# Expert routing in six batches instead of five, the last of one pair, and another order in the drain rounds

## What was changed

The batches close behind pairs 5, 11, 16, 20, 23 and 24 in place of 5, 11, 17, 22 and 24. In tiles they are 12, 12, 10, 8, 6 and 2, where they were 12, 12, 12, 10 and 4. The counts and places of the batches are now due in rounds 8, 14, 19, 23, 26 and 27 (before: 8, 14, 20, 25, 27). In rounds 26 and 27 TensorE counts ahead of the transposes and the gate product of pair u-2, and VectorE places right behind the choice. Since the counts of round 26 then lie in `p_g` when the transposes of pair 24 come, those wait until VectorE has read them. The wait of `counted` in the late rounds is on the logits of the pair before.

```diff
-ROUTED = (5, 11, 17, 22, NU - 1)
+ROUTED = (5, 11, 16, 20, 23, NU - 1)
...
                     if batch(u + 1, 3):
                         pe.wait_ge(v_cn, batch(u + 1, 3)[0] + 1)
+                    if u + 2 > NU and batch(u + 2, 3):
+                        pe.wait_ge(v_cn, batch(u + 2, 3)[0] + 1)
...
-                    if u - 2 < NU:
+                    if u <= NU:
                         pe.wait_ge(a_xt, u - 1)
                     else:
-                        pe.wait_ge(v_l, NU)
+                        pe.wait_ge(v_l, u - 2)
...
+                    if u > NU:
+                        counted(u)
                     if 0 <= u - 2 < NU:
                         turned(u - 2)
...
-                    counted(u)
+                    if u <= NU:
+                        counted(u)
                     if 0 <= u - 2 < NU:
                         gated(u - 2)
...
                     chosen(u)
+                    if u > NU:
+                        placed(u)
...
-                    placed(u)
+                    if u <= NU:
+                        placed(u)
```

## The program it belongs to

```python
xn = _layernorm(x)
x = x + gnn(xn, ...) + mix(xn, ...)              # rotation by m, attention
# feed-forward on h = _layernorm(x)
logits = h @ gate_w + gate_b
probs = softmax(logits)
idx = argmax(probs)
prb = probs[idx]
one_hot = jax.nn.one_hot(idx, E)
pos = (cumsum(one_hot, axis=0) * one_hot).sum(-1) - 1
kept = pos < C                                    # C = 977 rows for each expert
buf = zeros((E, C, D)).at[idx, pos_safe].set(h, mode='drop')
hmid = relu(einsum('ecd,edf->ecf', buf, w1) + b1)
ybuf = einsum('ecf,efd->ecd', hmid, w2) + b2
y = ybuf[idx, min(pos, C - 1)] * (prb * kept)
x = x + y
```

## Where the time went without the edit

| | |
|---|---|
| time, median of 3 | 2324.58 us (2324.19 to 2325.62) |
| profiled execution, its time | 2325.25 us |
| its span in the trace | 2323.5 us |
| TensorE / VectorE / ScalarE / GpSimd busy | 86% / 64% / 49% / 32% |
| interval between the additions of a pair's second tile (L1426), round without batch work | 19.74 us |
| the same, round that ends with the choice and count of batch 2 (1687.73 to 1708.30 us) | 20.57 us |
| TensorE idle until the first transpose of the experts (L1666) at 1855.96 us | 39.27 us |
| granted clock from 1785 to 1806 us, 1806 to 1822 us, 1822 to 1846 us | 0.84, 0.55, 0.50 |
| issues of L1168 in the 25 us behind 1809 us | 14 |

### Its profile

The page is one execution under the profiler, slowest core; times in us unless marked ns, Lnnn a source line. Parts: engine busy times, 40 slices in busy tenths (PEclk is TensorE's granted clock), DMA queues, the critical chain, the costliest instruction groups (busy, mean ns, idle before and its releaser), DMA issues. The chain is left out here.

```text
span 2323.5 us, 41475 instructions
## 1 busy us (share of the span) xinstructions
PE 1998.3 (86%) x13758; PEld 1329.7 (57%) x13758; DVE 1496.9 (64%) x3637; ACT 1130.3 (49%) x2943; POOL 745.7 (32%) x815
## 2 busy tenths in 40 slices
PE   1768888875289999999997999999999199999997
PEld 0222333332179999999996455555555166666665
DVE  5898888883178888888886455556564224444333
ACT  1545666657256666666663555555554022222221
POOL 1101111110067676767674000303030333323321
PEclk8888999998789999999998999999999599999998
DMA  2000000001130000000001011212120322223200
GB/s 86 25 21 23 28 27 28 30 21 67 79 140 0 0 0 0 0 0 0 0 0 38 26 54 54 72 52 74 54 78 28 94 96 86 79 96 102 93 26 7
DMA packets 69318, 103.90 MB, mean 45 GB/s; under 512 B 15559, under 2 KB 58252, under 8 KB 68438
## 3 DMA queue, kind: packets, MB, share of 16 engines
q1 hardware_dynamic: 48531, 71.97, 9.4%
q0 software_dynamic: 20672, 30.38, 4.6%
HBM read 57.48 MB, written 49.98 MB: 46 GB/s over the span
## 5 line engine op out<-in xcount | busy, mean ns | idle before, releaser
L994 ACT ACTIVATE st_F<-st_ps_s 125x512 f32<-125x512 f32 x400 | 206.6, 603 | 129.0 <-PE st_ps_s L932 129.0
L1348 ACT ACTIVATE at_F<-at_ps_s 128x500 f32<-128x500 f32 x400 | 202.9, 600 | 127.0 <-PE at_ps_s L1206 127.0
L1691 PE MATMUL ex_y<-ex_w,ex_hT 128*128 128x256 f32 (+1 forms) x1024 | 227.5, 380 | 0.0
L1681 PE MATMUL ex_h<-ex_XT,ex_w 128*128 128x465 f32 (+1 forms) x512 | 213.3, 577 | 1.7 <-DMA ex_w<-in_w 1.7
L1691 PEld LDWEIGHTS ex_y<-ex_w,ex_hT 128*128 128x128 f32 (+1 forms) x1024 | 187.4, 185 | 32.5 <-issue 3.2
L1767 DVE TENSOR_TENSOR ex_yo<-ex_y,ex_b 128x256 f32<-128x256 f32 x64 | 27.2, 424 | 267.0 <-PE ex_y L1691 266.2
L1714 ACT ACTIVATE ex_hT<-ex_h,ex_b 128x465 f32<-128x465 f32 (+1 forms) x128 | 85.6, 669 | 177.5 <-PE ex_h L1681 177.5
L321 ACT ACTIVATE ST<-pss 128x128 f32<-128x128 f32 (+3 forms) x644 | 167.6, 260 | 5.1
L201 PE MATMUL pq<-QP 128*128 128x128 f32 (+1 forms) x1104 | 167.5, 274 | 0.0
L1681 PEld LDWEIGHTS ex_h<-ex_XT,ex_w 128*128 128x128 f32 x512 | 98.0, 192 | 113.2 <-issue 109.2
L201 PEld LDWEIGHTS pq<-QP 128*128 128x128 f32 x1104 | 153.3, 192 | 5.0
(11 more groups left out here) (361 smaller groups left out, 4813.6 us busy)
## 6 DMA issues: line engine op xcount, KB each, us to landing
ex_w<-in_w SPq DMA_DIRECT2D x16, 1024.0 KB, 9.5
write_rows<-st_big SPq DMA_DIRECT2D x1, 7812.5 KB
ex_xr<-expert_rows SPq DMA_DIRECT2D x8, 903.0 KB
st_xs<-in_x POOLq DMA_DIRECT2D x50, 125.0 KB, 2.4
xT_tiles<-st_XK POOLq DMA_DIRECT2D x50, 125.0 KB, 2.4
at_xT<-xT_tiles SPq DMA_DIRECT2D x25, 250.0 KB
at_xs<-in_x SPq DMA_DIRECT2D x25, 250.0 KB
x_rows<-x SPq DMA_DIRECT2D x25, 250.0 KB
```

The lines of the kernel that those rows point to most:

```text
L994: a.activation(F[g][h][0:T, :], S[h][0:T, :], ACT.Square).then_inc(a_sq, 1)
L1348: a.activation(F[n % 2][h][:, :, :].rearrange("p g t -> p (g t)"), S[h][:, 0:2 * TW], ACT.Square).then_inc(a_sq, 1)
L1681: last = pe.matmul(p_h[n % 2][:, 0:hi - lo], w1s[:, b, k, f * P:(f + 1) * P], XT[b][:, k, lo:hi], start=(k == 0), stop=(k == KC - 1))
L1691: last = pe.matmul(p_y[n % 2][0:m, 0:C], hT[:, f, j * P:j * P + m], w2s[:, b, f, :], start=(f == 0), stop=(f == FC - 1))
```

## Expected

GpSimd's last fourteen scatters were the bound; +3.0, -1.7 and +2.7 us put pair 24's transposes 4.0 us later, yet fewer issues ended the tail near 1828.3, not 1833.37 us: 2324.6 - 5.1 = 2319.5 us, range 2317.0 to 2322.8.

## On the chip

About level: a run takes 0.40% less time than it did.

| | before | after |
|---|---|---|
| median, six runs each | 2324.39 us (2322.28 to 2325.62) | 2314.69 us (2313.02 to 2318.77) |
| ratio after / before | | 0.9960, 95% interval 0.9948 to 0.9973 |
| that is | | 9.3 us less, 6.3 to 12.1 |
| profiled execution, its span | 2323.5 us | 2314.1 us |

The change is faster, beyond the noise, by more than the forecast of 5.1 us and outside its range. The 9.3 us come from the ratio; the two medians are 9.7 us apart. The distance of the two spans is 9.4 us, and the trace after tells where it lies.

The account below looks back on a forecast made before the run.

Parts of the forecast that it names:

- the forecast of 5.1 us: End of the attention stage: last issue near 1828.3 us, 5.1 us less than 1833.37, giving 2319.5 us.
- the hole of 3.4 us: GpSimd's last fourteen scatters: one unexplained 3.4 us hole behind the third issue, where issues come every 1.50 us.
- GpSimd and not VectorE's last places set the end before: End of the attention stage: GpSimd's scatters end at 1833.37 us, though VectorE's last places were ready at 1820.60 us.
- six issues leave the burst: GpSimd's tail: six of fourteen tiles go out in rounds 24 and 25 under the matmuls; six issues, then two, remain.
- the wait of pair 24's transposes for batch 4's counts: Late rounds: batch 4's 6.1 us of operations ahead of the transposes, 3.4 us of places gone, net +2.7 us.
- the last two issues waiting for them: GpSimd's tail: six issues until 1824.6 us, the last two from about 1825.6 to 1828.3, last places near 1824.6.
- +3.0 for the added batch: Full rounds: one batch more, of eight tiles, falls into them and costs 3.0 us.
- -1.7 for round 25: Round 25 no longer chooses and counts, so the gate product of pair 23 comes about 1.7 us earlier.

## Looking back

### Why the prediction was wrong in size

**The main cause of the measured time.** The experts wait for GpSimd's scatters, and their last issue now comes sooner. From the last addition of pair 24 to the end of the last scatter's issue the kernel before took 29.67 us and the kernel after 22.22 us, and this held to 0.02 us in all three traces of before and all four of after (extra transposes in the experts' stage among them). From there to the experts' first product it took 27.99 and 27.80 us, so the gain reaches the experts. Of the 7.45 us, the burst is 12.36 shorter (24.09 us for fourteen issues and the hole of 3.4 us, against 11.73 for eight issues without it), and it starts 4.91 later, since batch 4 (counted from 0), which releases it now, has its places 9.52 us behind the last addition, where batch 3 had them 4.61 behind it. Holding batch 3's eight scatters back until the tail put 15.33 us into it (8 x 1.50 + 3.4 = 15.4) and took the time from 2314.69 to 2331.88 us (1.57 of these 17.2 us are slower first products of the experts in its trace); so the number of issues left, and where the hole falls, is what is paid.

**What the forecast had right.** That GpSimd and not VectorE's last places set the end before; that six issues leave the burst and the hole leaves with them; that the wait of pair 24's transposes for batch 4's counts costs time but less than that (forecast 2.7 us, measured 2.5: the transposes began 8.02 us behind the last addition in place of 5.51). The new order of the drain rounds adds to what the new batches give: with the new batches but the old order, batch 4 had its places 11.63 us behind the last addition, the tail took 24.26 us, and the time was 2316.97 us. There the last places came sooner than with the whole change and the end came later.

**The steps that failed.** Two terms make most of the 4.3 us between the forecast gain of 5.1 and the 9.4 us between the two profiled executions: the tail was put 1.1 us too long, and the sum put the speed of the experts' first products at no change, where they took 2.15 us less. The rounds add 0.7 us in this pair, two small stretches 0.5.

**The size of the tail.** The forecast had last places near 1824.6 us and the last two issues waiting for them, to an end at 1828.3 us; they came at 1822.60 us and the end at 1826.27. Counted from the last addition, which it had at 1805.0, the tail was put at 23.3 us and measured 22.22. Of these 1.1 us, 0.4 lie ahead of batch 4's places (9.9 forecast, 9.52 measured) and 0.7 between them and the last pair's (9.7 forecast, 9.03 measured). The operations had been copied from the batch of four tiles, whose reading of counts and places took 3.87 us, from 1816.73 to 1820.60, with a few of its small operations stretched (0.52, 0.44 and 0.43 us, where their like took 0.17 to 0.20) while GpSimd issued; for two tiles it took 3.25 us. With these 0.7 us less, the last two issues followed the six with a wait of 0.08 us for the places, where 0.7 was forecast.

**The rounds.** Net +1.3 us was forecast (+3.0 for the added batch, -1.7 for round 25). The profiled pair of executions shows +0.62, but the traces scatter: from the second addition of pair 0 to that of pair 24 took 480.10, 480.72 and 480.78 us with the old batches and 481.22, 481.26, 481.34, 482.43 and 482.85 us with the whole change, with or without the held-back scatters. The means differ by 1.3 us, as the term had it, but part of that is luck. In the profiled pair the added batch cost 3.1 us and the last interval gave 1.3 back, which would be +1.8; the batch ahead of it, now of ten tiles, took 1.4 us less than with twelve, which the forecast did not count, and a batch that is the same in both took 0.3 more. In one repeat of the change the batch of ten took 1.6 us more than in the profiled pair.

**What the sum left out: TensorE's clock.** Tail and rounds together are worth 7.45 - 1.3 = 6.15 us. The change measured 9.3 us (6.3 to 12.1) and, repeated, 7.4 (4.9 to 10.0). In the profiled pair 2.15 us of the 9.4 lie in the first 64 products of the experts, 28.63 us before and 26.48 after, because the granted clock was still at its lower level (0.50, that is 1.2 GHz) for the first 4 us of them before, and at the upper one (1.00, 2.4 GHz) from their start after. The Trainium skill, TensorE: Matmul & The Clock Gate, section What's actually happening, says that the same kernel can show different numbers of slow matmuls from run to run. The traces agree that it isn't one number, though across kernels with the same code for these products: 28.63 us before, 28.18 with the new batches and the old order, 28.05 with the scatters held back, and 26.48 with the whole change. No kernel was seen with both: both traces of the unaltered change show 26.48, and the only one of the unaltered kernel before shows 28.63, so chance isn't shown either. In these five traces the clock was late where TensorE had been idle for 32.67 us or more ahead of the experts' transposes, and early where it was 29.37 and 29.47 us; that speaks for the change, but five traces don't show it. Extra transposes up to the first products gave 26.48 us on both sides and a distance of 6.35 us by the medians, near the 6.15; yet they started the products 0.9 to 1.2 us later, and the kernel before gained only 0.2 us by them. With the shorter run of extra transposes, which left 28.18 us on both sides, the two traces were 6.3 us apart but the medians 10.2, with four executions of the one kernel. Whether the sooner clock belongs to the change stays open. The traces put the change at about 6 us without it; the four distances of medians (9.7, 10.2, 7.0 and 6.35 us) lie at or above that, and what makes the rest isn't shown. Single executions scatter as well: up to the second addition of pair 0, ahead of all that the change touches, the nine traces took from 1318.49 to 1322.98 us.

**The range.** It ended at 2317.0 us, 7.6 below the time before, and was drawn around the tail alone. A step in the first products was in reach of the trace before: the granted clock is 0.50 where the attention stage hands over, and their first 64 took 28.63 us where the next 64 took 26.21. With 1.1 us from the tail and 2.15 from there the forecast would have been 2316.2 us.

### What to carry to other kernels

Where one engine issues a burst behind the last useful work, count its issues and holes, and then the time at which the last large batch releases them: taking six of fourteen issues and a hole out (12.4 us) paid for a start 4.9 us later. The very last batch may come late as long as it comes before the burst ahead of it ends; asking for its result sooner, as the old order did, cost 2.0 us of the tail. Price small operations from rows of their own size in which none is stretched, and take a term of a few tenths of a per cent from more than one trace.

### What the runs showed of the hardware

- An idle time of 3.72 to 3.75 us in GpSimd's issues stood before the scatter of tile 39 (counted from 0) in all nine traces, whether that was the fourth issue of a burst, the sixth of another, or the sixth of one in the tail. It goes with this scatter and not with the state of the burst. The Trainium skill, Runtime: NRT & Kernel Launch, section Instruction fetch mechanics, says that each engine's instructions are refilled in blocks of 256; that would fit a fixed place, but no run here shows that it is the cause, or tells the place in the instructions from the fortieth scatter or its tile. The same section calls the cost of crossing such a boundary mostly hidden, where 3.4 us more than the usual 0.30 stood here.
- VectorE's product for the attention output (L1420, two operands in SBUF) took 2.07 us in place of 0.68 at 1734.29 us in the kernel before, where GpSimd's addition ran from 1734.55 us for 1.27 us. After the change the addition ran from 1711.73 us, ahead of the product at 1714.46 us, which took 0.68. The Trainium skill, SBUF — State Buffer, section SBUF: two separate sides, says that a VectorE operation with two SBUF inputs and a GpSimd operation that reads SBUF share a port pair, which the one that starts first keeps for its whole length while the other is blocked. The trace agrees on the size, with 1.39 us more beside a 1.27 us addition, but not on the order: the product's row starts 0.26 us ahead of the addition, and it is the product that is longer.
- 7.8 us of extra transposes with 2.4 us of idleness behind them left the first products of the experts slow (28.18 us): the clock was at 1.00 as the extra work ended, and was back at 0.50 from 1 us into the products, for some 3 us. Kept up to 1.5 us ahead of the products, they gave 26.48 us.
